# First layer's projections unrolled, their denominators taken per token, and the expert weights' norms counted between them

### Which function is being tuned?

```python
x = x + _L0_attn_ref(_layernorm(x, axis=-1), Wq, Wk, Wv, memory, memory_norm, memory_weight)
x = x + _L0_ffn_ref(_layernorm(x, axis=-1), gate_v, gate_g, gate_b, w1_v, w1_g, b1, w2_v, w2_g, b2)

# _L0_attn_ref: 16 query heads of 8, 8 key heads
q, k, v = x @ Wq, x @ Wk, x @ Wv
a_dot = softmax(q k / sqrt(8)) v
sigma_q = jax.nn.elu(q.reshape(B, S, 2, 64))
a_mem = (sigma_q @ memory) / (sigma_q @ memory_norm)[..., None]
w = jax.nn.sigmoid(memory_weight)
out = a_dot * (1.0 - w) + a_mem * w

# _L0_ffn_ref: 8 experts, hidden 512, every weight is normalised first
def _wn(v, g):
    n = jnp.sqrt(jnp.sum(v * v, axis=-1, keepdims=True))
    return v / jnp.maximum(n, 1e-12) * g[:, None]
```

### What does the change do?

`normalise_weights` is gone as a block. Its squares and sums are done inside `layer0_project`: three pieces per chunk in chunks 1 to 5 and two in chunk 6, squared by ScalarE after its copies, and summed by TensorE with one-column matmuls ahead of the chunk's `spread_inverse`. One root of 128x48 and one small reciprocal follow; the scale of the second weights is spread over partitions by matmuls with a diagonal, and the multiplication is done in two halves. The denominators are made per token (128 tokens by 2 for each of 4 tiles), inverted, widened by ScalarE and turned back by matmuls with the identity. ScalarE takes over the two halves of elu's input and the first bf16 part of q and k, and copies the numerator out of PSUM. The copy of h by GpSimd is left out. All loops over chunks are unrolled, and the loads of Wq, Wk, Wv and the memory are issued in the layer norm ahead.

```diff
 def mixture(nc, S, f):
 
 
-    if f.kind == "mask":
-        normalise_weights(nc, S, f)
     E, EG, K, kind = f.E, f.EG, f.K, f.kind
...
             pe.wait_ge(f.loaded, 16 * f.n_loads)
-            if kind == "mask":
-                pe.wait_ge(f.prep_done, 2)
             pe.wait_ge(S.ln_centered, base + NB + 4)
             route(0)
...
-def normalise_weights(nc, S, f):
...
+def layer0_attention(nc, S, inp, f):
+    a = new_attention(nc, S, "a0", 8, False)
     KV = a.KVH * DH
     with ExitStack() as ctx:
         def sb(name, shape, dt=F32):
             return ctx.enter_context(nc.sbuf_tensor(f"p0_{name}", shape, dt))
+        w = State()
+        w.loaded, w.count = S.sem("m0_loaded"), 16 * 8
+        w.q, w.kv, w.mem, w.norm = sb("wq", [D, D]), sb("wkv", [D, 2 * KV]), sb("mem", [P, P]), sb("norm", [P, 2])
+        S.clears += [w.mem, w.norm]
+        S.pending += [(w.q[:, :], inp["L0_attn_Wq"], w.loaded), (w.kv[:, 0:KV], inp["L0_attn_Wk"], w.loaded),
+                      (w.kv[:, KV:], inp["L0_attn_Wv"], w.loaded),
+                      (S.w_mem[:, :], across(inp["L0_attn_memory_weight"], 1), w.loaded)]
+        for g in range(2):
+            S.pending += [(w.mem[KV * g:KV * g + KV, KV * g:KV * g + KV], inp["L0_attn_memory"], w.loaded),
+                          (w.norm[KV * g:KV * g + KV, g:g + 1],
+                           inp["L0_attn_memory_norm"].rearrange("(p o) -> p o", o=1), w.loaded)]
+        layer_norm(nc, S, S.x, S.h)
+        layer0_project(nc, S, a, w, f)
+    attend(nc, S, a)
+    combine(nc, S, a, S.x, S.w_dot[:, 0:1])
+def layer0_project(nc, S, a, w, f):
...
+    E, HT = f.E, 4
+    JOBS = 2 * E + 1
+    jobs = ([f.w1[:, j * L:(j + 1) * L] for j in range(E)] + [f.w2[:, j * L:(j + 1) * L] for j in range(E)]
+            + [f.router])
+    def jobs_of(c):
+        return range(min(3 * (c - 1), JOBS), min(3 * c, JOBS)) if c >= 1 else range(0)
...
+        sq = [sb(f"sq{k}", [P, L]) for k in range(3)]
...
+        gain_spread = qk_ps[:, :, :].rearrange("p b (e d) -> p (b e) d", d=D)
...
         @block.tensor
         def _(pe):
...
+            def project(c):
                 pe.wait_ge(s.copied, 3 * c + 1)
...
+                nc.tensor.matmul(q_ps, w.q[:, :], S.h[:, chunk(c)], start=True, stop=True).then_inc(s.projected, 1)
                 pe.wait_ge(s.copied, 3 * c + 2)
...
+                nc.tensor.matmul(k_ps, w.kv[:, :], S.h[:, chunk(c)], start=True, stop=True).then_inc(s.projected, 1)
                 pe.wait_ge(s.copied, 3 * c + 3)
...
                 for t in range(TC):
...
+                    last = nc.tensor.matmul(v_ps[:, t, 0:KV], S.h[:, (c * TC + t) * P:(c * TC + t + 1) * P],
+                                            w.kv[:, KV:], start=True, stop=True)
+                last.then_inc(s.projected, 1)
+            def denominators(c):
+                pe.wait_ge(sigma, c + 1)
+                if c >= 1:
+                    pe.wait_ge(inverted, c)
+                for t in range(TC):
+                    last = nc.tensor.matmul(den[:, t, :], sg[:, t * P:(t + 1) * P], w.norm[:, :],
                                             start=True, stop=True)
...
+                last.then_inc(summed, 1)
+            def numerators(c):
+                if c >= 1:
+                    pe.wait_ge(num_copied, c)
+                nc.tensor.matmul(num[:, :], w.mem[:, :], sg[:, :], start=True, stop=True).then_inc(retrieved, 1)
+            def spread_inverse(c):
+                pe.wait_ge(widened, c + 1)
+                for t in range(TC):
+                    last = nc.tensor.matmul(spread[:, t * P:(t + 1) * P], inv_w[:, t, :, :].rearrange("p g n -> p (g n)"),
+                                            S.ident[:, :], start=True, stop=True)
+                last.then_inc(spread_inv, 1)
+            def count_squares(n):
+                pe.wait_ge(squared, n + 1)
+                if n < E:
+                    for t in range(HT):
+                        last = nc.tensor.matmul(sums[:, n * HT + t:n * HT + t + 1], sq[n % 3][:, t * P:(t + 1) * P],
+                                                S.ones[:, 0:1], start=True, stop=True)
+                elif n < 2 * E:
+                    for t in range(HT):
+                        last = nc.tensor.matmul(sums[:, 24 + n:25 + n], sq[n % 3][:, t * P:(t + 1) * P],
+                                                S.ones[:, 0:1], start=(t == 0), stop=(t == HT - 1))
+                else:
+                    last = nc.tensor.matmul(sums[:, 40:48], S.ones[:, :], sq[n % 3][:, 0:E], start=True, stop=True)
+                last.then_inc(counted, 1)
+            pe.wait_ge(w.loaded, w.count)
+            project(0)
+            project(1)
+            for c in range(NB):
+                denominators(c)
+                numerators(c)
+                if c + 2 < NB:
+                    project(c + 2)
+                for n in jobs_of(c):
+                    count_squares(n)
+                if c == NB - 1:
+                    pe.wait_ge(listed, 1)
+                    pe.wait_ge(s.copied, 3 * NB + 3)
+                    for n in range(E):
+                        last = nc.tensor.matmul(gain_spread[:, n, :], S.ones[:, :], diag[:, n, :], start=True, stop=True)
+                    last.then_inc(copied_out, 1)
+                spread_inverse(c)
         @block.scalar
         def _(act):
...
+            act.wait_ge(w.loaded, w.count)
+            nc.scalar.activation(S.w_mem[:, :], S.w_mem[:, :], ACT.Sigmoid).then_inc(opened, 1)
+            def copy_num(c):
+                act.wait_ge(retrieved, c + 1)
+                if c >= 1:
+                    act.wait_ge(merged, c)
+                nc.scalar.activation(num_f[:, :], num[:, :], ACT.Copy).then_inc(num_copied, 1)
+            def widen(c):
+                act.wait_ge(inverted, c + 1)
+                if c >= 1:
+                    act.wait_ge(spread_inv, c)
+                nc.scalar.activation(inv_w[:, :, :, :], inv_t[:, :, :].rearrange("p t (g o) -> p t g o", o=1)
+                                     .to_broadcast([P, TC, 2, KV]), ACT.Copy).then_inc(widened, 1)
+            for c in range(NB):
+                k = c % 2
+                act.wait_ge(s.projected, 3 * c + 1)
+                act.wait_ge(s.q_parts, c + 1)
+                nc.scalar.activation(qf[k][:, :], q_ps, ACT.Copy).then_inc(s.copied, 1)
+                act.wait_ge(s.copied, 3 * c + 4)
+                nc.scalar.activation(low[:, :], qf[k][:, :], ACT.Relu, scale=-1.0).then_inc(raised, 1)
+                if c >= 2:
+                    act.wait_ge(sigma, c - 1)
+                act.wait_ge(raised, 2 * c + 1)
+                nc.scalar.activation(e[k][:, :], low[:, :], ACT.Tanh, scale=0.5).then_inc(expd, 1)
+                act.wait_ge(s.stored[k], STORES * (c // 2) + STORES)
+                nc.scalar.activation(qp[k][:, 0, :], qf[k][:, :], ACT.Copy).then_inc(rounded, 1)
+                nc.scalar.activation(high[k][:, :], qf[k][:, :], ACT.Relu).then_inc(raised, 1)
+                act.wait_ge(s.projected, 3 * c + 2)
+                act.wait_ge(s.k_parts, c + 1)
+                nc.scalar.activation(kf[k][:, :], k_ps[0:KV, :], ACT.Copy).then_inc(s.copied, 1)
+                act.wait_ge(s.copied, 3 * c + 5)
+                nc.scalar.activation(kp[k][:, 0, :], kf[k][:, :], ACT.Copy).then_inc(k_rounded, 1)
+                act.wait_ge(s.projected, 3 * c + 3)
+                nc.scalar.activation(vf[k][:, :, :], v_ps[:, :, 0:KV], ACT.Copy).then_inc(s.copied, 1)
+                for n in jobs_of(c):
+                    if n == 0:
+                        act.wait_ge(f.loaded, 16 * f.n_loads)
+                    if n >= 3:
+                        act.wait_ge(counted, n - 2)
+                    nc.scalar.activation(sq[n % 3][:, 0:jobs[n].shape[1]], jobs[n], ACT.Square).then_inc(squared, 1)
+                if c >= 1:
+                    copy_num(c - 1)
+                    widen(c - 1)
+            act.wait_ge(counted, JOBS)
+            nc.scalar.activation(f.norms[:, :], sums[:, :], ACT.Sqrt).then_inc(rooted, 1)
+            copy_num(NB - 1)
+            widen(NB - 1)
...
         @block.vector
         def _(dve):
...
+            chain = Chain(dve, step)
+            def split_q(c):
+                k = c % 2
+                dve.wait_ge(rounded, c + 1)
+                chain(nc.vector.tensor_tensor(q_rest[:, :], qf[k][:, :], qp[k][:, 0, :], ALU.subtract))
+                dve.wait_ge(s.stored[k], STORES * (c // 2) + STORES)
+                chain(nc.vector.tensor_copy(qp[k][:, 1, :], q_rest[:, :]))
+                nc.vector.tensor_tensor(qp[k][:, 2, :], q_rest[:, :], qp[k][:, 1, :], ALU.subtract).then_inc(s.q_parts, 1)
+            def elu(c):
+                k = c % 2
                 dve.wait_ge(expd, c + 1)
...
+                if c >= 1:
+                    dve.wait_ge(summed, c)
+                    dve.wait_ge(retrieved, c)
```

(199 more changed lines are left out.)

38 lines of the change are left out of this document (4 added, 34 removed).

### What does the profiler show before the change?

The page is one execution under the profiler, slowest core; times in us unless marked ns, Lnnn a source line. Parts: engine busy times, 40 slices in busy tenths (PEclk is TensorE's granted clock), DMA queues, the critical chain, the costliest instruction groups (busy, mean ns, idle before and its releaser), DMA issues. The chain is left out here.

```text
span 3998.1 us, 44732 instructions
## 1 busy us (share of the span) xinstructions
PE 3313.5 (83%) x12501; PEld 1548.3 (39%) x12573; DVE 2547.3 (64%) x4074; ACT 1793.1 (45%) x2808; POOL 1220.8 (31%) x1036
## 2 busy tenths in 40 slices
PE   5499996999997598867897788888878788489998
PEld 2122225444444254434544233333333254454443
DVE  6888864433346576745433699999999853545444
ACT  2066661444435255533332676776776422212121
POOL 3211110000002222210000699999999800210000
PEclk7699996999997699978798888999899979789999
DMA  3222200000001432110000333333333210000000
GB/s 101 63 72 62 61 28 26 0 0 0 0 27 45 117 98 86 55 34 0 1 0 23 125 143 138 145 143 136 144 148 138 95 40 3 0 0 0 0 0 21
DMA packets 112299, 232.33 MB, mean 58 GB/s; under 512 B 27461, under 2 KB 82138, under 8 KB 94618
## 3 DMA queue, kind: packets, MB, share of 16 engines
q1 hardware_dynamic: 108026, 228.54, 17.0%
q0 software_dynamic: 4096, 1.59, 0.2%
HBM read 191.98 MB, written 34.87 MB: 57 GB/s over the span
## 5 line engine op out<-in xcount | busy, mean ns | idle before, releaser
L1103 DVE TENSOR_REDUCE a_top<-a_sc 128x1 f32<-128x512 f32 (+3 forms) x1024 | 545.2, 585 | 175.8 <-PE a_sc L980 105.3
L2033 DVE TENSOR_TENSOR_SCAN a_g<-a_decay,a_drive 128x512 f32<-128x512 f32 x512 | 588.1, 1202 | 32.6 <-ACT a_drive L1953 32.3
L2096 POOL TENSOR_TENSOR a_g<-a_g,a_spread 128x1024 f32<-128x1024 f32 x256 | 599.6, 2360 | 27.8 <-DVE a_g L2033 27.7
L1061 ACT ACTIVATE a_prob<-a_st 128x1024 f32<-128x1024 f32 (+2 forms) x512 | 419.3, 862 | 323.9 <-PE a_st L997 206.8
L571 DVE TENSOR_TENSOR f_s<-f_a,f_spread 128x512 f32<-128x512 f32 x392 | 269.5, 688 | 441.3 <-PE f_spread L429 193.7
L1813 PE MATMUL a_y<-a_g,ident 128*128 128x512 f32 x1024 | 498.0, 628 | 55.1 <-POOL a_g L2096 51.2
L402 PE MATMUL f_hid<-h,f_w 128*128 128x512 f32 x784 | 407.8, 602 | 0.6 <-DVE h L493 0.6
L411 PE MATMUL f_y<-f_s,f_w 128*128 128x512 f32 x784 | 402.9, 596 | 4.5 <-DVE x L581 3.6
L977 PE MATMUL a_sc<-a_k,a_q 96*128 96x512 bf16 (+3 forms) x1024 | 309.0, 357 | 34.7 <-DMA a_k<-a_k_rows 32.5
L1813 PEld LDWEIGHTS a_y<-a_g,ident 128*128 128x128 f32 x1024 | 202.6, 203 | 344.0 <-issue 248.5
L1937 ACT ACTIVATE a_decay<-a_delta,a_capped_a 128x512 f32<-128x512 f32 x512 | 331.7, 709 | 6.5 <-DVE a_g L2033 5.9
(11 more groups left out here) (362 smaller groups left out, 5077.2 us busy)
## 6 DMA issues: line engine op xcount, KB each, us to landing
a_spread<-a_bc_rows SPq DMA_DIRECT2D x128, 1024.0 KB, 4.6
a_q<-a_q_rows SPq DMA_DIRECT2D x192, 96.0 KB
a_pv_rows<-a_pv_sb SPq DMA_DIRECT2D x64, 256.0 KB, 2.1
a_k<-a_k_rows SPq DMA_DIRECT2D x288, 32.0 KB
a_k<-a_k_rows SPq DMA_DIRECT2D x288, 16.0 KB
a_num<-a_pv_rows SPq DMA_DIRECT2D x16, 256.0 KB, 3.6
a_q_rows<-p_qp SPq DMA_DIRECT2D x24, 128.0 KB
a_q_rows<-a1q_qp SPq DMA_DIRECT2D x24, 128.0 KB
```

The lines of the kernel that those rows point to most:

```text
L1061: nc.scalar.activation(prob[w % 2][:, j, 0:width(kp)], st[:, j % 2, 0:width(kp)], ACT.Exp, scale=a.scale).then_inc(s.exp_done, 1)
L1103: nc.vector.tensor_reduce(top[:, t, n:n + 1], sc[:, slot(4 * n + t) % 3, 0:w], AX.X, ALU.max).then_inc(s.maxed, 1)
L2033: nc.vector.tensor_tensor_scan(g[:, n % 8, k, way], decay[:, n % 4, k, way], drive[:, k, way], 0.0, ALU.mult, ALU.add).then_inc(scanned, 1)
L2096: nc.gpsimd.tensor_tensor(g[:, n % 8, :, :], g[:, n % 8, :, :], spread[:, pair % 4, 2 + n % 2:3 + n % 2, :].to_broadcast([P, H2, L]), ALU. ...
```

### What were the times without the change?

| what | time |
|---|---|
| median of three runs | 3994.05 us |
| the profiled execution, its span | 3999.98 us, 3998.1 us |
| PE, DVE, ACT, POOL busy over the span | 83%, 64%, 45%, 31% |
| stretch 36.5 to 150 us: PE, DVE, ACT, POOL busy | 54.40, 96.48, 19.00, 36.17 us of 113.50 |
| granted TensorE clock in that stretch, and in 620 to 652 us | 0.68, 0.62 |
| a VectorE reciprocal of 128x512 f32 (lines 1302 and 1310) | 3.35 us each |
| VectorE on the q split of a chunk: line 1290, 1293, 1118, 1119, 1121, 1122 | 0.42, 0.42, 0.42, 0.69, 0.43, 0.69 us |
| VectorE on elu and merge beside the reciprocals: line 1301, 1303, 1304, 1311, 1312 | 0.42 to 0.83, 0.69, 0.69, 0.69, 0.75 us |
| a ScalarE copy, square or tanh of 128x512 | 0.60, 0.63, 0.63 us |
| two q matmuls of a chunk at the low clock, at the full one | 2.05, 1.08 us |

### Did it help?

Run time went down by 1.8%.

The changed kernel takes 3923.61 us in the median of four runs (3916.37 to 3926.24), beside 3994.52 us for the kernel before. The ratio is 0.982, with a 95% interval of 0.980 to 0.984: it is 71 us faster, by an interval from 64 to 80 us. The forecast was 3928 us, in a range of 3905 to 3952.

What follows compares the result with a forecast made beforehand. Two stretches between barriers were taken to stand wholly on the path: the block of norms (41.5 us) and the VectorE-bound projections (about 20 us saved). With some chance of more, 66 us off 3994 gave 3928 us, range 3905 to 3952.

Steps and rivals of the forecast that it cites:

- block of norms: From 621.66 us to the mixture's first matmul at 663.12, wholly on the path between barriers; leaving it out returns 41.5 us.
- the projections: Stretch between barriers, bound by VectorE (96.48 of 113.50 us busy); claimed to save about 20 us, perhaps less, up to 40.
- Start: First matmul of the projections near 37 us in place of 43.3, since its loads have landed; saves 6.5 us.
- Interval: From one elu to the next in the projections: 13.5 us for five chunks, 9.5 for two, 86 in place of 103.
- The loop: In the projections, sums wait for squares, widening behind them, next squares for sums: 12 us at full clock, 19 at low.
- VectorE's floor: VectorE alone would need about 9.3 us a chunk in the projections; doubted to be reached in chunks 1 to 6.
- Tail: Last elu to the barrier grows from 9.0 us to about 13, for gains, diagonal and scaling of the second weights.
- some chance of more: Added to 41.5 + 20 for the whole kernel, so that 66 us were taken off 3994.
- the way to a slower kernel: TensorE at low clock, unrolled code late, loop over 20 us a chunk: ending near 4010 us; slower given 0.02.

### Why was the prediction right, and where it was off?

The main cause of the gain is that the block of norms no longer stands between `combine` and the mixture. It was put at 41.5 us, as the whole distance from its first square to the mixture's first matmul. In the trace the stretch from `combine` to the mixture fell from 62.0 to 20.4 us, by 41.6, and with that block alone left out the kernel before took 3952.4 us in place of 3993.4, 41.1 us less. The block had three engines working one behind the other with a barrier on either side and hid nothing else, so its length could be read as its price.

The second cause is the projections. The forecast had them about 20 us shorter, of a start 6.5 earlier, seven intervals 17 shorter and a tail 4 longer. The trace has 22.0:

- Start. The first q matmul went from 43.32 to 36.49 us, 6.8 us, because its loads had landed in the norm ahead. With the loads put back into the projections the matmul started at 42.34 and attention 6.9 us later; in that kernel's total (3925.6 us) this can't be told from the spread.
- Interval. It was said that VectorE alone would need 9.3 us a chunk, and that a loop through TensorE's sums, ScalarE's squares and the widening would hold five chunks at 13.5 us, with 9.5 for two, 86 us in all for seven. It measured 82.6 us (49.77 to 132.41), 11.8 on average. The loop is real: with one sum in place of 17 the interval fell to 9.9 us, and with all sums kept but the widening put ahead of the squares the seven intervals fell from 82.9 to 73.6 us, VectorE's wait for the turned inverse from 11.8 to 4.3. So what costs is first the order on ScalarE, not the number of matmuls. The loop was somewhat mis-sized: the five intervals from the second denominators to the seventh (59.01 to 121.58) took 12.5 us each in place of 13.5, the other two 10.0 in place of 9.5. How much of that is the clock, no run separates.
- VectorE's floor was mis-sized the other way, 9.3 us where 9.9 were measured with one sum in place of 17. The 9.3 is the old interval of 14.7 less the removed passes and some waiting (0.8 us by the sum, as much as the wait for the denominators), with the other passes left as they were. The waits went (VectorE was busy 39.17 of 40.00 us), but passes grew: the first subtraction of the q split from 0.69 to 1.11 us on average, the cast behind it from 0.48 to 1.05. In the changed kernel this cast takes 0.43 us alone, 1.26 to 1.28 behind a GpSimd pass over k that has already started, and 0.852 on average. (VectorE's first pass of elu, listed at 0.42 to 0.83 us for the kernel before, also reached 1.38 there, and 0.985 on average.) The Trainium skill, SBUF — State Buffer, section "SBUF: two separate sides", calls the port pair of VectorE and GpSimd "an exclusive lock, not a bandwidth split". The trace agrees: the cast that began at 98.88, while GpSimd subtracted from 98.73 to 99.88, took 1.28 us and ended 0.28 behind it, and the cast that began at 84.80, ahead of GpSimd's subtraction at 84.92, took 0.43.
- Tail. 13 us were forecast from the last elu to the barrier, in place of 9.0. It is 13.9 (132.41 to 146.31): gains, the diagonal's sixteen matmul instructions of 3.37 us together, and two scalings of 2.28. With the new projections and none of the weights' work in them it was 9.2.

The sum was where the reasoning was loosest. Its terms gave 41.5 + 20 = 61.5 us, and 66 was written with "some chance of more" for the rest, which no row carried. The touched stages brought 63.6, and the other 7 of the measured 71 us came from stages that the change doesn't touch, where nothing at all had been forecast. That the end came within 5 us of 3928 is therefore in part luck.

Those 7 us need not be scatter. With nothing but the loops of the old projections unrolled the kernel took 3985.3 us beside 4000.0, 14.7 us less, while the first layer's attention started only 0.6 us earlier. In the profiled executions the second layer's attention takes 379.4 and 384.9 us in the two kernels with looped projections, and 366.7 to 376.2 in the six with unrolled ones. TensorE waits there twice for several us without a releaser, both times where the attention's own loop, which no kernel unrolls, goes back to its start: 14.3 and 14.0 us together in the two kernels with looped projections, 5.5 to 7.1 in the six others. That unrolling the projections makes the program faster is shown by the timed runs; that this attention is one of the places is seen in one profile of each kernel (7.5 of 15.9 us between the two spans); how the one causes the other is not shown. Position of the later loops' code is one candidate: the Trainium skill, Runtime: NRT & Kernel Launch, section "Instruction fetch mechanics", says that a taken branch whose target isn't among the pages held costs a fetch before the engine goes on. The two waits stand at such branches, but no run here moves the code alone. The granted clock is another: it was 0.889 to 0.894 in the runs of the kernel before and 0.895 to 0.898 with the loops unrolled, and whether it is cause or consequence of the shorter waits stays open.

What the forecast named as the way to a slower kernel, TensorE at the low clock with the unrolled code late and intervals above 20 us, did not come: the granted clock over the projections was 0.70 (36.5 to 146.3 us), in place of 0.67 in the kernel before, and 0.73 from 60 to 120 us, and the longest interval was 14.1 us.

The halves do not add up to the whole. The block left out gives 41.1 us, the new projections without sums 54.4, together 95.5; the change gives 71. Of the difference of some 25 us, 17.6 lie in the projections (109.8 us with the weights' norms counted in them, 92.2 without) and are the price of the sums, gains and scaling there; the rest lies in how far the untouched stages moved.

### What carries over to other kernels?

A phase that stands between two barriers with engines waiting in turn is worth its whole length when it is moved under another phase, less what it adds to the chains there; 41.6 us cost 17.6 here, and about 9 of these were only the place of two passes in ScalarE's order. When work is threaded into a pipeline, put it behind what the other engines wait for, and look for a loop that runs from one chunk through the new work into the next. And time a long program end to end even for a local change: with the loops of one stage unrolled the program became 14.7 us faster, though that stage ended only 0.6 us earlier.

### What did the runs show that was not expected?

- Unrolling 8 chunks of a stage that is bound by VectorE took 0.4 us off its interval (14.8 to 14.4) and 14.7 us off a program of 4000, by the profiles nearly all of it outside that stage.
- A cast of 128x512 to bf16 on VectorE, priced at 0.43 us, averaged 0.852 in the changed kernel and 1.052 in the kernel with one sum, where VectorE had almost no waits left.
- The 64 one-column matmuls for the sums (128 instructions) kept TensorE busy for 16.9 us (9.4 + 7.5), though they fill 40 columns of results.
